# Last attention: exponentials without the accumulator, row sums on VectorE

**Profile.** How to read it: one execution, slowest core, us unless ns; L and a number is a source line. 1 busy time by engine, 2 the same in 40 slices (tenths; PEclk the granted TensorE clock), 3 DMA queues, 4 the chain that set the end, 5 groups by cost and what they waited for, 6 DMA issues and landing times.

```text
span 687.2 us, 13305 instructions
## 1 busy us (share of the span) xinstructions
PE 604.0 (88%) x4481; PEld 507.1 (74%) x4481; DVE 394.8 (57%) x1289; ACT 326.7 (48%) x1042; POOL 169.1 (25%) x206
## 2 busy tenths in 40 slices
PE   4799999899989999979999888999999788876486
PEld 4567776679877887757998877999988455556386
DVE  4987888645666676775534664111135566686022
ACT  1366767730035555433443114443432899950364
POOL 7743353100030000113212104112102233134144
PEclk9899999999999999989999999999999899976699
DMA  7300000031089300000117000111100000001462
GB/s 228 84 2 1 2 1 1 1 123 31 17 211 232 76 1 1 1 1 1 33 46 225 14 1 1 32 57 35 31 16 1 1 1 1 1 1 46 132 185 79
DMA packets 33407, 33.58 MB, mean 49 GB/s; under 512 B 8129, under 2 KB 26941, under 8 KB 33350
## 3 DMA queue, kind: packets, MB, share of 16 engines
q1 hardware_dynamic: 31013, 29.17, 16.2%
q10 hardware_dynamic: 1472, 2.10, 1.0%
q0 software_dynamic: 864, 1.59, 0.7%
HBM read 22.54 MB, written 10.76 MB: 48 GB/s over the span
## 4 chain that ended last, share of the span: by engine, by line
PE 60%; DVE 20%; ACT 9%; issue 4%; POOL 3%; DMA 2%; SPq 2%; POOLq 0%; ACTq 0%; DVEq 0%
PE bank L1264 16%; PE bank L752 6%; ACT pr L988 5%; PE bank L791 4%; PE bank L727 4%; PE bank L799 3%; PE bank L806 3%; PE bank L1244 3%; PE bank L1246 3%; PE bank L1245 3%; DVE rope L866 3%; DVE rope L869 2%; DVE stats L523 2%; DVE pr L890 2%; PE bank L735 2%
## 5 line engine op out<-in xcount | busy, mean ns | idle before, releaser
L1422 DVE SCALAR_TENSOR_TENSOR x<-bank,r_cb,x 128x128 f32<-128x128 f32 x192 | 54.2, 345 | 112.8 <-PE bank L1264 112.0
L538 POOL TENSOR_TENSOR rstd<-ve,exponent 128x1 f32<-128x1 f32 (+1 forms) x50 | 32.2, 644 | 273.0 <-DVE ve L528 270.3
L988 ACT ACTIVATE pr<-sc,mx 128x77 f32<-128x77 f32 x256 | 88.4, 348 | 19.9 <-DVE mx L910 19.7
L998 ACT ACTIVATE pT<-bank 77x512 f32<-77x512 f32 x96 | 56.3, 586 | 35.1 <-PE bank L799 34.8
L799 PE MATMUL bank<-ident,pr 128*77 128x128 f32 x384 | 62.3, 288 | 6.9 <-DVE pr L890 6.7
L1331 ACT ACTIVATE hT<-bank,spare 128x512 f32<-128x512 f32 x64 | 42.5, 691 | 49.4 <-PE bank L1246 49.4
L799 PEld LDWEIGHTS bank<-ident,pr 128*77 128x77 f32 x384 | 48.4, 156 | 23.5 <-issue 18.6
L1264 PEld LDWEIGHTS bank<-we,hT 128*128 128x128 f32 x512 | 62.8, 200 | 1.9 <-DMA we<-in_L_experts 0.7
L1264 PE MATMUL bank<-we,hT 128*128 128x128 f32 x512 | 63.1, 284 | 0.5 <-DMA we<-in_L_experts 0.5
L1264 PEld LDWEIGHTS bank<-spare,hT 128*128 128x128 f32 x512 | 59.5, 192 | 1.2
L1264 PE MATMUL bank<-spare,hT 128*128 128x128 f32 x512 | 59.5, 275 | 0.0
(11 more groups left out here) (264 smaller groups left out, 1231.8 us busy)
## 6 DMA issues: line engine op xcount, KB each, us to landing
sent<-far SPq DMA_DIRECT2D x1, 8514.0 KB, 40.3
spare<-in_L_experts SPq DMA_DIRECT2D x16, 256.0 KB, 3.1
hT<-in_L_experts SPq DMA_DIRECT2D x15, 256.0 KB, 3.0
we<-in_L_experts SPq DMA_DIRECT2D x24, 128.0 KB, 2.1
wide_weights<-in_L_experts SPq DMA_DIRECT2D x1, 2048.0 KB, 9.4
pairs<-sent SPq DMA_DIRECT2D x8, 129.0 KB, 3.1
wide_weights<-in_L_xattn_w_kv ACTq DMA_DIRECT2D x2, 512.0 KB, 5.9
qT<-sent SPq DMA_DIRECT2D x6, 129.0 KB, 2.6
```

Of the source, the lines that this page charges most:

```text
L988: last = nc.scalar.activation(pr[:, g, i, :], sc[:, g, i, :], ACT.Exp, bias=mx[:, g, i:i + 1], accum_out=total[:, g, i:i + 1])
L998: nc.scalar.activation(pT[g][:, :, :], bank[0:K, :].rearrange("p (h t) -> p h t", h=G), ACT.Copy)\
L1422: last = v.scalar_tensor_tensor(x[:, tile, :], bank[:, t * D:(t + 1) * D], s3["cb"][:, tile, bass.ds(2 * i + j, 1)], x[:, tile, :], ALU.mu ...
```

**Old kernel.**

- median of 3 runs: 696.77 us (694.89 to 697.39)
- the profiled execution's own time: 688.93 us
- its span: 687.2 us
- granted TensorE clock, mean: 0.949
- busy, share of the span: TensorE 88%, VectorE 57%, ScalarE 48%, GpSimd 25%
- last attention's pipeline: about 531 to 615 us

**Computes.**

```python
def _L3_xattn_ref(query, key, value, attention_mask, Wq, Wk, Wv, Wo):
    q = split_heads(query, Wq, Lq)
    k = split_heads(key, Wk, Lk)
    v = split_heads(value, Wv, Lk)
    scores = jnp.einsum('bhqd,bhkd->bhqk', q, k) / jnp.sqrt(jnp.float32(D_HEAD))
    causal = jnp.triu(jnp.ones((Lq, Lk), bool), k=1)
    scores = jnp.where(causal[None, None], NEG_INF, scores)
    key_valid = attention_mask.astype(bool)[:, None, None, :]
    scores = jnp.where(key_valid, scores, NEG_INF)
    attn = jax.nn.softmax(scores, axis=-1)
    ctx = jnp.einsum('bhqk,bhkd->bhqd', attn, v)
    ctx = ctx.transpose(0, 2, 1, 3).reshape(B, Lq, D)
    return ctx @ Wo.T
...
x = x + jnp.tanh(g_xattn[3]) * _L3_xattn_ref(_layernorm(x, axis=-1), ctx_1024, ctx_1024, mask_BxS2_if1, ...)
x = x + jnp.tanh(g_ffn[3]) * _L3_ffn_ref(_layernorm(x, axis=-1), ...)
```

**Change tried.** In the last attention the exponentials no longer write their row sums through the accumulator. VectorE adds up the rows of a whole group in one reduction (`add_up`, which was there for attention 1), placed behind the next group's maximum; the reciprocal moves behind it and waits for it. Attention 0 keeps the accumulator.

```diff
             def invert(g, b):
-                v.wait_ge(sem(f"sum{n}" if n == 1 else f"probs{n}"), NG * b + (g + 1))
+                v.wait_ge(sem(f"probs{n}" if n == 0 else f"sum{n}"), NG * b + (g + 1))
                 v.reciprocal(rc[:, g, :], total[:, g, :]).then_inc(sem(f"inverse{n}"), 1)
...
                     if m.masked:
-                        if weights:
+                        if weights and n == 0:
                             invert(*before)
                         after(v, use)
                         v.tensor_reduce(mx[:, g, :], raw, AX_X, ALU.max, negate=True).then_inc(sem(f"max{n}"), 1)
+                        if weights and n == 3:
+                            add_up(*before)
+                            invert(*before)
                         if weights:
                             divide(*before)
                         return
...
                     if (g, b) == (NG - 1, B - 1):
-                        if n == 1:
+                        if n != 0:
                             add_up(g, b)
                         invert(g, b)
                         divide(g, b)
...
                     for i in range(G):
-                        last = nc.scalar.activation(pr[:, g, i, :], sc[:, g, i, :], ACT.Exp, bias=mx[:, g, i:i + 1],
-                                                    accum_out=total[:, g, i:i + 1])
+                        if n == 0:
+                            last = nc.scalar.activation(pr[:, g, i, :], sc[:, g, i, :], ACT.Exp, bias=mx[:, g, i:i + 1],
+                                                        accum_out=total[:, g, i:i + 1])
+                        else:
+                            last = nc.scalar.activation(pr[:, g, i, :], sc[:, g, i, :], ACT.Exp, bias=mx[:, g, i:i + 1])
                     last.then_inc(sem(f"probs{n}"), 1)
```

**Estimate beforehand.** The prediction took VectorE to replace ScalarE as pacemaker of the last attention: six steady batches gain 2.1 us, the last loses 2.8 us, net +0.7 us. That gives 697.5 us, between 693.5 and 701.0.

**Effect.** Run time went up by 1.2%.

The changed kernel takes 701.65 us (median of 5 runs, 696.78 to 702.96) against 696.65 us for the kernel before (median of 5, 692.87 to 697.39); the ratio is 1.0122 with a 95% interval of 1.0082 to 1.0162. It is slower. The ratio compares fast executions alone, and it is not the quotient of these two medians, which are 5.0 us apart (1.0072). The profiled execution took 702.41 us, its span is 700.6 us, its mean granted clock 0.930.

What follows compares the result with a forecast made beforehand.

Steps and rivals of the forecast that it cites:

- ScalarE sets the pace before the change, and VectorE after it: Last attention's steady rounds: ScalarE's exponentials and accumulator reads set the pace before; VectorE becomes the pacemaker, about 8.9 us per batch.
- The four accumulator reads of a group give ScalarE 0.4 to 0.75 us: Last attention: dropping 16 accumulator reads per batch, 0.19 us each but partly overlapped, frees 1.6 to 3.0 us of ScalarE time.
- The sum and the reciprocal behind it cost VectorE 0.7 us per group: Last attention: 0.48 us for the reduction plus about 0.2 us waiting for the reciprocal, 2.8 us per batch.
- a steady batch comes to 8.9 us: Last attention: VectorE's 5.6 us busy plus 2.8 us gives 8.4 us, plus some 0.5 us of waits; 9.25 us before.
- Unsaid in the sum: Steady batches: VectorE's earlier busy time, 5.6 of 9.25 us, was carried over unchanged beneath the added 2.8 us.
- The waits that the prediction put on VectorE: Steady batches: some 0.5 us per batch in which VectorE waits for the output projection and the scores behind it.
- The clock has no term in the steady batches: Steady batches: forecast without any clock change; only the last batch mentions TensorE's granted clock, 0.70 there.
- The last batch, where the layer norms fill VectorE, loses 2.8 us: Last batch: VectorE is busy 9.47 of 10 us, so four groups pay 0.7 us in full, a little covered by TensorE.
- six at 0.35 us, 2.1 us: Last attention: each of six steady batches gains about 0.35 us, 2.1 us together.
- The balance of nearly nothing: Whole kernel: steady gain of 2.1 us against 2.8 us lost in the last batch, net +0.7 us; within 0.5% given 0.62.
- The forecast's faster case: Last attention: 0.2 us waits vanish, batches fall to 8.4 us, about 693 us in all; faster by over 0.5% given 0.18.

**Why the prediction was wrong.**

The prediction was no change (697.5 us, 693.5 to 701.0); the kernel became slower, 1.0122 times the time before. The main cause is a collision that the sum did not hold. GpSimd spreads the next batch's keys over the heads in one operation per batch (2.26 us), and VectorE's division scales a group's weights by their row sums. **The added row sum pushes one division per batch behind the start of the spreading, and this division then waits for GpSimd's operation to end: 1.87 us instead of 0.48 us.** With the same change, but with the spreading cut in two and each half put behind a division, every division took 0.48 us and the kernel 692.62 us, 0.9967 times the time before. The kernel before with the same cut took 692.20 us.

A steady batch is one between two output projections ahead of the layer norms.

- *ScalarE sets the pace before the change, and VectorE after it.* Right. In a steady stretch of 10 us VectorE's busy time rose from 6.05 us to 9.19 us, or 8.96 us without the collision, and ScalarE's fell from 9.61 to 7.29.
- *The four accumulator reads of a group give ScalarE 0.4 to 0.75 us.* A little less: the exponentials of a group start 0.34 us apart with the read (566.22, 566.56 us) and about 0.25 us apart without it (a group from 566.88 us to the next operation at 567.88 us). A read recorded as 0.19 us costs 0.09 us, 0.37 us per group.
- *The sum and the reciprocal behind it cost VectorE 0.7 us per group, so that a steady batch comes to 8.9 us.* The term is right: without the collision the sum's start lies 0.71 us ahead of the division's, and a batch took 8.89 us, against 9.25 us before. That the total is right as well is partly luck. It was added up from 8.4 us of work, on 5.6 us before, and 0.5 us of waiting; a whole batch shows 6.0 us of work before, and without the collision 8.05 us of work and 0.84 us idle.
- *Unsaid in the sum: VectorE's other operations take what they took before.* This is the step that failed. The old busy time was carried over, with the division at its old 0.47 us wherever it came to stand. A batch of the changed kernel took 10.27 us at the full clock, and 8.89 + (1.87 - 0.48) = 10.28 us. The waits that the prediction put on VectorE were those on TensorE; GpSimd was left out altogether.
- *The clock has no term in the steady batches.* Wrong in part. In the changed kernel TensorE stands idle 1.75 us per batch for the late division. The granted clock was 1.00 from 545 to 565 us and then 0.83 to 0.84 for three stretches of 10 us, and the three batches there took 11.1 to 11.6 us: about 3.3 us in all beyond 10.27 each. Without the collision the clock was 1.00 there. That the idle time brings the clock down is what these runs suggest; the clock was not varied by itself.
- *The last batch, where the layer norms fill VectorE, loses 2.8 us.* Right in size, over two stretches: up to the seventh projection it lost 2.0 us (13.38 against 11.37 us, and 13.37 us without the collision), and up to the eighth 0.9 us more (8.1 against 7.2 us). Without the collision the five steady batches give back 46.26 - 44.41 = 1.85 us, where six at 0.35 us, 2.1 us, were forecast. The balance of nearly nothing agrees with the run without the collision, 692.62 against 692.20 us. (The forecast's faster case, 5.1 us won and 2 us lost, comes to 693.7 us and not 693.)

In the traces the five steady batches lost 8.36 us: five divisions at 1.39 us and 3.3 us at the lower clock, together 10.2 us, less the 1.85 us won. With the 2.9 us of the last two stretches that is 11.3 us, less 0.85 us that the stretch up to the first projection won (19.41 against 20.26 us): 10.4 us. The profiled spans differ by 13.4 us; 3.3 us of that lie ahead of the last attention, in code that the change doesn't touch. The runs differ by less than this pair of traces: 8.5 us by the ratio (1.22% of 696.65 us), 5.0 us by the medians. The traces' mean clocks differ too (0.949 before, 0.930 after). One execution of the changed kernel had a mean clock of 0.949 and took 696.78 us; the five of the kernel before at 0.948 to 0.951 took 688.70 to 689.99 us. So at like clocks some 7 to 8 us are left, though on one execution of the changed kernel.

The trace before the change already showed such waits. In its steady batches the spreading took 2.61 us instead of 2.26 us: a division that began 0.02 us behind it went first. The next division met the end of the spreading (start us, us, engine, line, operation):

```profile
572.25 2.61 POOL L1048 TENSOR_TENSOR pairs<-k,headmask 128x1232 f32<-128x1232 f32 x1 [6.63 <-ACT k L982]
...
574.65 0.55 DVE L890 TENSOR_TENSOR pr<-pr,rc 128x308 f32<-128x308 f32 x1
```

GpSimd ended at 574.86 us, and the division 0.34 us later, at 575.20 us. At 528.62 us a layer norm's operation takes 2.28 us, against a median of 0.335 us, beside the first spreading (528.56 us, 2.27 us). In the first attention the same division line takes up to 0.99 us while GpSimd works.

That it is the place of the division and not VectorE's work is shown by the kernel before with a needless reduction of 0.47 us per group: behind the division it cost nothing (694.73 us, ratio 0.9995), ahead of it the division came 0.40 us after GpSimd's start, took 2.20 us, and the kernel took 710.48 us (ratio 1.0206).

The Trainium skill, in "SBUF — State Buffer", section "Who interferes with whom", states a mechanism: VectorE has a pair of SBUF ports in common with GpSimd, the pair is held as an exclusive lock, a VectorE instruction with two SBUF inputs contends with a GpSimd instruction that reads SBUF, and the order of issue decides which of the two blocks. The traces agree: the division reads two SBUF tiles and ended 0.34 us after GpSimd's operation; beside the spreading, the row sum (0.46 us) and, in the kernel before, the mask addition, which reads one of its tiles from PSUM (573.28 us, 0.48 us), were not stretched. No run here shows the ports themselves.

**What to carry to other kernels.**

When an edit moves a VectorE instruction that reads two SBUF tiles, look at what GpSimd does at that moment, before and after; a duration can't be carried along as a constant. Other instructions can be held up too: the layer norm's operation above (2.28 instead of 0.335 us) reads one tile and two columns. In the profile the sign is a group whose greatest duration is far above its median, or, while it is still harmless, an engine off the path whose operation is longer in some rounds than alone (2.61 against 2.26 us). An operation off the path that holds up one on it can be cut and placed behind it: here two halves of 1.22 us cost GpSimd 0.18 us more and took the loss away.

**What was not expected of the hardware.**

Between GpSimd's and VectorE's recorded starts, 0.02 us apart, VectorE got through first although GpSimd's record begins earlier; at 0.40 us and at 0.73 us GpSimd did. So recorded starts 0.02 us apart don't tell which of the two goes first, and a few tenths of a microsecond decided on 2% of the time. How many tenths was not tried.

In the trace the loss was larger than the block itself: after three divisions held up by 1.4 us each the granted clock was 0.83 to 0.84 over 30 us, and batches took 11.1 to 11.6 us instead of 10.27 us. Both traces with the long divisions show a lower clock in the steady batches, and none of the four without it does. It is not shown that the one causes the other, nor that every execution has it: one execution of the changed kernel had a mean clock of 0.949, like the profiled one of the kernel before.
